# Edge lists loaded in pieces and tables built first; no meeting of the engines between the experts and the query loop

## The chip, the core and the metric

The kernel runs on one core of a Trainium2 chip. The core has five engines with a queue of instructions each: TensorE (PE in the profile), VectorE (DVE), ScalarE (ACT), GpSimd (POOL) and SyncE (SP), which here only issues transfers. Engines wait for each other on semaphores. The metric is the device time of one execution in microseconds, lower is better.

## The reference, cut to what matters

A graph of 3125 nodes with 256 features and 53125 edges, sorted by destination, goes through two layers. Layer 0 adds a weighted sum over the edges, a linear attention and a mixture of eight experts; layer 1 adds a second sum over the edges, a second linear attention with a feed-forward part, and slice attention.

```
edge_index = jnp.stack([src, dst])
xn = _layernorm(x, axis=-1)
x = x + _L0_gnn_ref(xn, src, dst, edge_weight, ...) + _L0_mix_ref(xn[None], ...)[0]
x = x + _L0_ffn_ref(_layernorm(x, axis=-1)[None], ...)[0]
xn = _layernorm(x, axis=-1)
x = x + _L1_gnn_ref(xn, edge_index, ...) + _L1_mix_ref(xn[None], ...)[0]
x = x + _L1_ffn_ref(_layernorm(x, axis=-1)[None], ...)[0]
```

The sum over edges is `segment_sum(edge_vals[:, None] * X[edge_src], edge_dst)`.

## The kernel before

**Tiles.** The nodes lie in T = 25 tiles of TK = 125 rows; five tiles make a block, so that NB = 5 blocks of `X` are loaded and normalised. `X` (the stream), `XN` (its normalised form), `KQ` (keys and queries, transposed) and `HT` (the sum over the edges, transposed) stay in on-chip memory.

**Edges.** They are cut into 84 groups of 5 chunks of 128. For a chunk GpSimd gathers 128 rows of a table in DRAM with one indirect DMA (`fill`, L663) into a ring of 24 slots in layer 0 and 10 in layer 1; VectorE builds one-hot matrices (`one_hots`); TensorE multiplies them (`group`); VectorE adds the result into `HT` (`add`). Groups are spread over the other loops by lists: `K_GROUPS` names the steps of the key loop that have one, `Q_GROUPS` those of the query loop.

**Start.** SyncE loads the destination list, the source list and the weights of the edges (L551), 83 rows of 640 entries and a rest of 5 each, into `KQ`, after VectorE has filled rows 64 to 83 of all three with padding. Behind them, on the same queue, come the ten loads of `X`. VectorE takes block 0's statistics (`block_stats`, L1652 to L1660), then works the lists up (`indices`, L1602 to L1616), TensorE transposes them, and `tables` (L1621 to L1627) writes the index tables between blocks 1 and 2; `vectors` (L1632 to L1641) comes a block later. GpSimd computes the inverse roots of a block (L654), `block_bias` (L1667) the shifts, and ScalarE writes the 25 normalised tiles (`normed`, L1258). SyncE stores each finished block to the gather table in DRAM (L567). The first gather waits for all ten of these stores.

**Key loop.** Steps 0 to 26. In a step TensorE multiplies tile s-1 by the key and query weights (L757, `pb<-fsx,stg`), transposes tile s, does a group if it is due, and transposes the keys and queries of tile s-2; ScalarE copies, scales and takes exponentials (L1249, L1277, L1279), VectorE works on the softmax (L1701 to L1714). ScalarE comes to step 0 only after all 25 tiles are normalised.

**The meeting.** At the end of a phase each engine drains, adds one to the semaphore `phase`, and waits for `ended(i)`, which is the sum of `ENDS` up to i. `ENDS[3]` is 4: after the experts TensorE, ScalarE, VectorE and GpSimd all meet. GpSimd comes last: it clears `HT` (L718) and drains (L719). SyncE waits for `ended(3)` too, and then loads the weights of the next stage. Then comes the query loop (`q_step`), of the same form as the key loop; its first group is at step 5, where VectorE already waits for `t_clear`, the end of the clearing.

## Time and profile before

| | us |
|---|---|
| median of three runs (1599.17 to 1599.88) | 1599.66 |
| profiled execution, its own time | 1598.13 |
| profiled execution, span from first to last instruction | 1596.2 |
| TensorE busy | 1415.1 |
| VectorE busy | 893.6 |
| GpSimd busy | 925.2 |
| ScalarE busy | 538.7 |

The mean granted clock of TensorE is 0.967. In forty equal slices of the span TensorE's busy share is 9 tenths or more nearly everywhere; it is lower in the first three slices (0, 3 and 8 tenths), in two near the middle (slices 21 and 22, 8 and 9), in the four slices from 24 on, and near the end. The chain of waits that ended last shows only the last 44 us, so stretches are read by themselves.

### The profile page before, as it was taken

The numbers are of one execution on the slowest core, as the hardware profiler recorded it, in microseconds if no ns is written. First come the engines' busy times: TensorE is split into PE (matmuls) and PEld (weight loads), VectorE is DVE, ScalarE is ACT, GpSimd is POOL, SyncE is SP. The second block draws the span as 40 slices with busy tenths as digits, with TensorE's granted clock in tenths as the row PEclk, the third lists the DMA queues.
The fourth block names the chain that finished last, engine by engine and source line by source line (L and its number), as shares of the span: only waits on it lengthen the run. The fifth ranks groups of instructions, "written<-read, shape, count | busy, mean of one in ns | idle before, by whom it ended". The sixth has DMA issues, their size and how long they took to land. (4 is left out here: it accounts for less than half of the span.)

```text
span 1596.2 us, 26875 instructions
## 1 busy us (share of the span) xinstructions
PE 1415.1 (89%) x9242; PEld 1233.4 (77%) x9242; DVE 893.6 (56%) x2993; ACT 538.7 (34%) x1463; POOL 925.2 (58%) x1006
## 2 busy tenths in 40 slices
PE   0387799999999999999958979789999999999579
PEld 0266689999999999989845668588888888888357
DVE  0674466666666666666528864246555666556412
ACT  0452234434343443334414321013434334434210
POOL 1374476666667566765116657567777767676030
PEclk9999899999999999999989999699999999999869
DMA  3642332333233232322004323223332323232102
GB/s 90 181 151 67 97 90 80 94 89 94 77 90 90 87 89 77 104 77 82 8 10 131 109 80 106 80 83 90 87 89 84 95 78 90 87 89 82 32 7 74
DMA packets 64885, 135.52 MB, mean 85 GB/s; under 512 B 15996, under 2 KB 37108, under 8 KB 64750
## 3 DMA queue, kind: packets, MB, share of 16 engines
q0 software_dynamic: 39936, 109.11, 23.6%
q1 hardware_dynamic: 23612, 23.74, 4.9%
q8 instruction: 75, 1.23, 0.3%
q10 hardware_dynamic: 1202, 0.95, 0.2%
q14 instruction: 60, 0.49, 0.1%
HBM read 124.14 MB, written 9.60 MB: 84 GB/s over the span
## 5 line engine op out<-in xcount | busy, mean ns | idle before, releaser
L663 POOL DMA_INDIRECT big<-table,src_i x416 | 409.9, 985 | 181.0 <-issue 91.7
L663 POOL DMA_INDIRECT KQ<-table,src_i x416 | 397.1, 955 | 139.8 <-issue 109.4
L757 PE MATMUL pb<-stg,big 128*128 128x125 f32 x2400 | 314.5, 278 | 0.5 <-ACT stg L1249 0.5
L757 PEld LDWEIGHTS pb<-stg,big 128*128 128x128 f32 x2400 | 292.1, 193 | 6.4 <-issue 1.0
L1359 ACT ACTIVATE stg<-pb,vT 128x125 f32<-128x125 f32 x400 | 123.9, 362 | 284.0 <-PE pb L757 283.6
L757 PEld LDWEIGHTS pb<-onehot,big 128*128 128x128 f32 x1664 | 201.7, 194 | 16.8 <-DMA big<-table,src_i 7.5
L757 PE MATMUL pb<-onehot,big 128*128 128x96 f32 x1664 | 204.7, 277 | 6.1 <-DMA big<-table,src_i 5.4
L757 PEld LDWEIGHTS pb<-onehot,KQ 128*128 128x128 f32 x1664 | 198.3, 192 | 14.7 <-issue 11.3
L757 PE MATMUL pb<-big,stg 128*125 128x256 f32 x800 | 205.9, 380 | 0.4 <-ACT stg L1359 0.4
L757 PE MATMUL pb<-onehot,KQ 128*128 128x96 f32 x1664 | 198.1, 274 | 1.2 <-issue 0.6
L1885 DVE SCALAR_TENSOR_TENSOR X<-pb,rt,X 125x256 f32<-125x256 f32 x200 | 96.5, 483 | 166.3 <-PE pb L757 163.5
L757 PEld LDWEIGHTS pb<-big,stg 128*125 128x125 f32 x800 | 136.6, 188 | 13.6 <-ACT stg L1359 0.8
L1538 DVE TENSOR_SCALAR onehot<-iota,dst_r,w_e 128x96 f32<-128x96 f32 x416 | 110.9, 341 | 2.2 <-issue 1.3
L757 PE MATMUL pb<-WA,fsx 128*125 128x512 f32 x200 | 97.2, 610 | 1.4 <-ACT fsx L1249 1.4
L757 PE MATMUL pb<-big 128*125 128x256 f32 (+2 forms) x416 | 96.6, 383 | 0.0
L1552 DVE TENSOR_TENSOR HT<-HT,pb 128x192 f32 x168 | 58.4, 348 | 55.4 <-PE pb L757 54.7
L757 PEld LDWEIGHTS pb<-big 128*125 128x125 f32 (+1 forms) x416 | 77.3, 193 | 11.3 <-issue 0.9
L1541 DVE TENSOR_SCALAR onehot<-iota,dst_r 128x96 f32<-128x96 f32 x416 | 84.6, 279 | 0.3 <-issue 0.2
L761 PE MATMUL pb<-ident,stg 125*128 125x125 f32 (+3 forms) x264 | 53.1, 287 | 28.7 <-DVE stg L1522 9.7
L1441 ACT ACTIVATE big<-pb,small 128x125 f32<-128x125 f32 x200 | 59.5, 363 | 41.4 <-PE pb L757 41.1
L761 PEld LDWEIGHTS pb<-ident,stg 125*128 125x128 f32 (+3 forms) x264 | 36.4, 164 | 47.1 <-DVE stg L1522 19.0
L649 POOL TENSOR_TENSOR st<-st,neghalf 125x1 f32<-125x1 f32 x75 | 42.6, 573 | 47.8 <-DVE st L1517 46.7
(284 smaller groups left out, 1858.9 us busy)
## 6 DMA issues: line engine op xcount, KB each, us to landing
KQ<-table,src_i POOLq DMA_INDIRECT x416, 2.8
big<-table,src_i POOLq DMA_INDIRECT x416, 2.8
big<-in_L_ffn_w_dram SPq DMA_DIRECT2D x2, 2048.0 KB, 13.2
table<-tq SPq DMA_DIRECT2D x25, 125.0 KB
out_dram<-stg SPq DMA_DIRECT2D x25, 125.0 KB
X<-in_x_dram SPq DMA_DIRECT2D x5, 560.0 KB
table<-XN SPq DMA_DIRECT2D x5, 560.0 KB
stg<-in_L_mix_W_dram SPq DMA_DIRECT2D x2, 1024.0 KB, 5.2
```

What stands on the lines that cost most here:

```text
L649: nc.gpsimd.tensor_tensor(st_[:, 8:9], st_[:, 7:8], neghalf[:, 0:1], ALU.pow).then_inc(out.s, 1)
L663: nc.gpsimd.indirect_dma_start(out=rings[layer][i], out_offset=None, in_=table[layer], in_offset=bass.IndirectOffsetOnAxis(ap=src_i[:, c:c ...
L757: return pe.matmul(o, l, r, start=start, stop=stop, skip_group_check=True)
L761: return pe.transpose(o, i, ident[0:k, 0:k])
L1359: ins = nc.scalar.activation(m_gb[e % 2][:, a, :], bank(e % 2, 128, TK, a * TK), ACT.Gelu, bias=vT[:, b:b + 1])
L1441: ins = nc.scalar.activation(e_gb[:, a, :], bank(2 + (a // 2) % 2, 128, TK, (a % 2) * TK), ACT.Gelu, bias=bm[:, a:a + 1])
L1538: ins = v.tensor_scalar(onehot[:, g % 2, k, :], iota[:, :], dst_r[:, one(c)], w_e[:, one(c)], ALU.is_equal, ALU.mult)
L1541: ins = v.tensor_scalar(onehot[:, g % 2, k, :], iota[:, :], dst_r[:, one(c)], None, ALU.is_equal)
L1552: v.tensor_tensor(o, o, i, ALU.add)\
L1885: v.scalar_tensor_tensor(out=Xt, in0=bank(2 + e % 2, TK, D), scalar=rt[:, u, e:e + 1], in1=Xt, op0=ALU.mult, op1=ALU.add).then_inc(m_acc.s, 1)
```

## The change

1. **Pieces.** Each edge list is loaded as rows 0 to 63, 64 to 79 and 80 to 82, and the rest. Only the second piece waits for padding, and only for its own list's.
2. **Tables first.** VectorE does `indices` before the statistics of block 0, `tables` right after them, and `vectors` a block earlier.
3. **Normalising interleaved.** ScalarE normalises `K_LEAD` = 15 tiles, then two more ahead of each of the key loop's first five steps. The key loop's groups stand at steps 13, 16, 19, 22 and 25 in place of 10, 14, 18, 22 and 26.
4. **No meeting.** `ENDS[3]` is 3, GpSimd's drain after the clearing goes, and TensorE, ScalarE and VectorE no longer wait for `ended(3)`. TensorE waits for the experts' last results, and at step 5 for the last `t_x`. SyncE and GpSimd still wait for `ended(3)`.

```
-K_GROUPS = (10, 14, 18, 22, 26)
+K_GROUPS = (13, 16, 19, 22, 25)
+K_LEAD = 15
...
-        ENDS = (3, 3, 3, 4, 3, 3, 3, 4)
+        ENDS = (3, 3, 3, 3, 3, 3, 3, 4)
...
-            sp.wait_ge(*s_pad.done(1))
             at = FULL * GK * EC
-            for o, v in ((e_i[:, 1], dst), (e_i[:, 0], src), (e_f[:, 2], edge_weight)):
-                load(o[0:FULL], v[0:at].rearrange("(g k e) -> g k e", k=GK, e=EC), s_idx)
+            for i, (o, v) in enumerate(((e_i[:, 1], dst), (e_i[:, 0], src), (e_f[:, 2], edge_weight))):
+                vg = v[0:at].rearrange("(g k e) -> g k e", k=GK, e=EC)
+                for lo, hi in ((0, 64), (64, 80), (80, FULL)):
+                    if lo == 64:
+                        sp.wait_ge(*s_pad.done(i + 1))
+                    load(o[lo:hi], vg[lo:hi], s_idx)
                 load(o[FULL:NG, 0, 0:REST], v[at:E].rearrange("(a e) -> a e", a=1), s_idx)
...
             nc.gpsimd.memset(HT[:, :, :], 0.0).then_inc(t_clear.s, 1)
-            pool.drain().then_inc(phase, 1)
             pool.wait_ge(*ended(3))
...
             pe.drain().then_inc(phase, 1)
-            pe.wait_ge(*ended(3))
+            pe.wait_ge(*m_g.done(NE * T))
+            pe.wait_ge(*m_acc.done(NE * T))
...
                 if s == Q_GROUPS[0]:
+                    pe.wait_ge(*t_x.done(T))
                     left_out(1)
...
-            for t in range(T):
+            for t in range(K_LEAD):
                 normed(t)
...
             for s in range(T + 2):
+                for t in range(K_LEAD + 2 * s, min(K_LEAD + 2 * s + 2, T)):
+                    normed(t)
                 k_step(s, half(s), half(s - 1), half(s - 2))
...
             act.drain().then_inc(phase, 1)
-            act.wait_ge(*ended(3))
...
-            v.memset(e_i[64:NG, 0], 0)
-            v.memset(e_f[64:NG, 2], 0.0)
             v.memset(e_i[64:NG, 1], -1).then_inc(s_pad.s, 1)
+            v.memset(e_i[64:NG, 0], 0).then_inc(s_pad.s, 1)
+            v.memset(e_f[64:NG, 2], 0.0).then_inc(s_pad.s, 1)
...
-                dve.wait_ge(*s_idx.done(6))
+                dve.wait_ge(*s_idx.done(12))
...
             for b in range(NB):
+                if b == 0:
+                    indices()
                 block_stats(b)
                 if b == 0:
-                    indices()
+                    tables()
                 if b:
                     block_bias(b - 1)
                 if b == 1:
-                    tables()
-                if b == 2:
                     vectors()
...
             dve.drain().then_inc(phase, 1)
-            dve.wait_ge(*ended(3))
```

On SyncE, at the very start, the lists before are six loads ahead of `X`:

```order
L551 DMA KQ<-in_dst_dram 83x640
L551 DMA KQ<-in_dst_dram 1x5
L551 DMA KQ<-in_src_dram 83x640
L551 DMA KQ<-in_src_dram 1x5
L551 DMA KQ<-in_edge_weight_dram 83x640
L551 DMA KQ<-in_edge_weight_dram 1x5
L551 DMA X<-in_x_dram 112x5x256
```

On SyncE in the changed kernel, the same place from the second list on:

```order
L552 DMA KQ<-in_src_dram 64x640
L552 DMA KQ<-in_src_dram 16x640
L552 DMA KQ<-in_src_dram 3x640
L552 DMA KQ<-in_src_dram 1x5
L552 DMA KQ<-in_edge_weight_dram 64x640
L552 DMA KQ<-in_edge_weight_dram 16x640
L552 DMA KQ<-in_edge_weight_dram 3x640
L552 DMA KQ<-in_edge_weight_dram 1x5
L552 DMA X<-in_x_dram 112x5x256
```

Twelve loads now stand ahead of `X`, of 64, 16, 3 and 1 rows.

On ScalarE, where normalising (`XN<-X,NMR,LN`) goes over into the key loop, before:

```order
L1258 ACTIVATE XN<-X,NMR,LN 125x256 x25
L1249 ACTIVATE stg<-pb 128x250 x2
L1277 ACTIVATE stg<-pb,LN 125x128
L1279 ACTIVATE stg<-stg,LN 125x128
L1249 ACTIVATE stg<-pb 128x250
```

and in the changed kernel:

```order
L1263 ACTIVATE XN<-X,NMR,LN 125x256 x17
L1254 ACTIVATE stg<-pb 128x250
L1263 ACTIVATE XN<-X,NMR,LN 125x256 x2
L1254 ACTIVATE stg<-pb 128x250
L1282 ACTIVATE stg<-pb,LN 125x128
L1284 ACTIVATE stg<-stg,LN 125x128
L1263 ACTIVATE XN<-X,NMR,LN 125x256 x2
```

The loop's first copy comes after 17 tiles instead of 25; the other eight tiles stand two by two in the next four steps.

On VectorE, at the start, the changed kernel's order from the lists to the second block (the statistics of block 0 are the `BN_STATS` row ahead of `base`; before, they stood ahead of the row that is first here, and the `base` and `src_i` rows stood behind the second block's statistics):

```order
L1620 SCALAR_TENSOR_TENSOR KQ<-KQ,small 84x640
L1622 TENSOR_REDUCE x_left<-KQ 84x1
L1658 BN_STATS bs<-X 125x6 x5
L1661 BN_AGGR MV<-bs 125x2 x5
L1663 TENSOR_SCALAR LN<-MV 125x5
L1664 RECIPROCAL LN<-LN 125x5
L1665 TENSOR_TENSOR LN<-LN,MV 125x5
L1666 TENSOR_SCALAR LN<-LN 125x5
L1627 CAST base<-pb 1x84
L1630 CAST src_i<-pb 128x420
L1630 COPY dst_r<-pb 128x420
```

The same instructions stand there in another order; none is added or dropped.

## Rows read from the trace of the kernel before

**Rows 1.** The page: busy time of the engines; a DMA issue with its landing.
```profile
PE 1415.1 (89%) x9242; PEld 1233.4 (77%) x9242; DVE 893.6 (56%) x2993; ACT 538.7 (34%) x1463; POOL 925.2 (58%) x1006
...
stg<-in_L_mix_W_dram SPq DMA_DIRECT2D x2, 1024.0 KB, 5.2
```

**Rows 2.** Timeline of SyncE, the start: start us, us, what, count.
```profile
4.07 0.99 SPq L551 DMA_DIRECT2D KQ<-in_dst_dram  x2
5.11 11.29 SPq L551 DMA_DIRECT2D KQ<-in_src_dram  x2
...
22.82 18.75 SPq L551 DMA_DIRECT2D X<-in_x_dram  x10
```

**Rows 3.** Stretches: length, busy PE, PEld, DVE, ACT, POOL, clock, DMA share, GB/s.
```profile
15.00:20.00 5.00, 0.00 (x0) 0.00 (x0) 0.00 (x0) 0.00 (x0) 0.00 (x0) 1.00 0.07 25
...
75.00:80.00 5.00, 3.94 (x22) 2.75 (x20) 3.28 (x14) 3.13 (x10) 3.78 (x5) 1.00 1.10 359
```

**Rows 4.** Timeline, VectorE at the start; in brackets idle before it and its releaser.
```profile
40.10 1.73 DVE L1652 BATCH_NORM_STATS2 bs<-X 125x6 f32<-125x256 f32 x5 [35.47 <-DMA X<-in_x_dram]
...
43.17 0.82 DVE L1602 CAST KQ<-KQ 84x1280 f32<-84x1280 int32 x1
...
47.77 1.72 DVE L1652 BATCH_NORM_STATS2 bs<-X 125x6 f32<-125x256 f32 x5
...
63.14 0.16 DVE L1667 SCALAR_TENSOR_TENSOR NMR<-MV,LN 125x5 f32<-125x5 f32 x1
```

**Rows 5.** Timeline, from normalising to the key loop and the first gathers.
```profile
63.33 5.02 ACT L1258 ACTIVATE XN<-X,NMR,LN 125x256 f32<-125x256 f32 x10 [0.56 <-DVE NMR L1667]
...
68.67 2.07 PE L757 MATMUL pb<-fsx,stg 128*125 128x256 f32 x4 [10.77 <-ACT stg L1249]
...
74.51 1.16 POOL L663 DMA_INDIRECT KQ<-table,src_i  x1 [9.25 <-issue]
75.98 0.95 POOL L663 DMA_INDIRECT KQ<-table,src_i  x1 [0.30 <-issue]
```

**Rows 6.** Timeline of TensorE, steps of the key loop: 7, 8, 11, 15.
```profile
84.23 1.04 PE L757 MATMUL pb<-fsx,stg 128*125 128x256 f32 x4
...
86.31 1.03 PE L757 MATMUL pb<-fsx,stg 128*125 128x256 f32 x4
...
93.93 1.03 PE L757 MATMUL pb<-fsx,stg 128*125 128x256 f32 x4
...
102.98 1.03 PE L757 MATMUL pb<-fsx,stg 128*125 128x256 f32 x4
```

**Rows 7.** Timeline, from the end of the experts into the query loop.
```profile
820.32 3.38 PE L757 MATMUL pb<-WA,fsx 128*125 128x512 f32 x4 [0.47 <-ACT fsx L1249]
...
824.79 0.17 DVE L1869 TENSOR_SCALAR LN<-LN 125x3 f32<-125x3 f32 x1
...
825.84 5.48 POOL L718 MEMSET HT<- 128x6442 f32 x1
...
836.04 0.68 PE L761 MATMUL pb<-ident,XN 125*128 125x125 f32 x2 [12.34 <-POOLq L719]
...
837.24 3.78 PE L757 MATMUL pb<-WB,fsx 128*125 128x512 f32 x4 [0.52 <-ACT fsx L1249]
...
837.69 1.02 POOL L663 DMA_INDIRECT big<-table,src_i  x1 [6.37 <-issue]
...
841.87 1.98 PE L757 MATMUL pb<-WB,fsx 128*125 128x512 f32 x4 [0.47 <-ACT fsx L1249]
```

**Rows 8.** Timeline of TensorE, the first group of the query loop.
```profile
854.43 2.37 PE L757 MATMUL pb<-onehot,big 128*128 128x96 f32 x20
```

**Rows 9.** DMA issues of 831 to 856 us: count, median us from issue to landing.
```profile
big<-table,src_i POOLq DMA_INDIRECT x11, 8.7
```

**Rows 10.** Stretches around the meeting, columns as in Rows 3.
```profile
824.00:826.00 2.00, 0.00 (x0) 0.00 (x0) 0.89 (x5) 0.00 (x0) 0.96 (x2) 0.96 0.17 51
...
836.00:838.00 2.00, 1.44 (x3) 0.78 (x4) 0.00 (x0) 0.38 (x1) 0.31 (x1) 0.50 0.27 62
```

## The prediction

> **What bounds the kernel now.** I read the page first, then stretches of the span, then the timeline of each engine where TensorE is idle. TensorE is busy for 1415.1 us [rows 1] and almost without a break from the key loop on, so an edit is worth what it takes out of TensorE's idle stretches. The change works on two of them. The first is the start: TensorE's first matmul of the key loop begins at 68.67 us, and it had waited for ScalarE [rows 5]. Behind ScalarE stands VectorE, and behind VectorE a transfer: it sat idle for 35.47 us until block 0 of `X` had landed at 40.10 [rows 4]. The second is the meeting after the experts: TensorE idle for 12.34 us until GpSimd's drain ended [rows 7].
>
> **Pieces and tables first.** Why does `X` land at 40.10? From 15 to 20 us the DMA engines move 25 GB/s at a mean share of 0.07, one sixteenth; from 75 to 80 they move 359 GB/s [rows 3]. So the loads of 83 rows keep one engine of sixteen busy, and `X` queues behind them: its issue starts only at 22.82, since the queue stood full for most of the 11.29 us of the source list's pair [rows 2]. The lists are 249 rows of 2560 bytes, 637 KB, hence 25 us of one engine. In pieces of 64, 16 and 3 rows the busiest engine gets 4+1+1 rows of each list, 18 in all, 46 KB or 1.8 us. A rule of the Trainium skill, "DMA: Bandwidth & Descriptors", section "Why a DMA increments its semaphore by 16 and not by 1", says that a load runs on the largest number of engines up to 16 that divides its outermost dimension: 83 gives one, 64 and 16 give sixteen. The trace agrees as far as it goes (share 0.07); that 64 rows spread is a step of its own, and I take it because the kernel's stores of 112 rows and loads of 128 rows share the stretch with 359 GB/s [rows 3].
>
> When do the lists land? Twelve loads at the 0.5 us of the pair at 4.07 (0.99 for two) [rows 2] are 6 us; they start near 1 us and wait about a microsecond for padding, so the last is issued at 8. No row has the landing of so small a load: it is above zero and below the 5.2 us of a megabyte [rows 1]. I take 2, nearer to the small end, so the lists are there at 10 (8 to 13). VectorE then does the same work as from 40.10 on, lists first: 47.77 less 43.17 is 4.6 us for `indices`, so block 0's statistics begin at 14.6. `X` is issued from 8 on; a block is 640 KB, 1.8 us at 359 GB/s, so block 0 is there by about 12.5 and each later one sooner than VectorE's 4 us per block needs it. At the worst rate, a block in 5 us, block 0 comes at 15, and nothing is lost but half a microsecond. TensorE's transposes of the lists lie under block 0's statistics. From VectorE's start to the shift of block 3 before was 63.14 - 40.10 = 23.0 us [rows 4]; now 10 + 23.0 = 33.0. **The chain moves by 30.1 us** (27 to 32).
>
> **Interleaving.** Before, ten normed tiles (5.02 us) lay between that shift and the loop [rows 5]. Now two do, 1.0 us: **4.0 us more**. The other eight come back inside steps 1 to 4. In the first two of these TensorE is itself slow (2.07 us for four matmuls that later take 1.04 [rows 5, 6]), so ScalarE's 1.0 us lies beside it; in the other two ScalarE is close to full. Give back 0 to 4.0, taken 2.0.
>
> The store of the last block moves later relative to the loop: tile 24 is ready near 46, and the way from the last tile to the first gather was 74.51 - 68.35 = 6.2 us [rows 5], so gathers start near 52.5 and five of them (1.25 us apart) with their landing make group 0 ready near 61. The loop's pace is 2.08 us a step [rows 6], so step 13 comes near 62 to 64: no wait, with a margin of 1 to 3 us. That the first group moved from step 10 is what keeps this. Later groups need 6.25 us of gathers and stand three steps apart, 6.2 us and the group's own time.
>
> **Groups.** Four steps with a group took 102.98 - 93.93 = 9.05 us, 0.7 above four plain ones [rows 6]. The number of groups is the same. At three steps apart there is less slack between two groups; I bound this by nothing and by another 0.7 for each of four, 2.8, and take 1.0.
>
> The start thus gives 30.1 + 4.0 - 2.0 - 1.0 = **31.1 us** (25 to 35). Nothing between the key loop's end and the experts waits for a time of the clock's own: the contexts, the fold, and their weight loads are each released by the phase before.
>
> **No meeting.** TensorE's drain ends with its own last matmul, 820.32 + 3.38 = 823.7; the experts' sums that it waits for are older. So its first transposes start at 823.8 instead of 836.04: **12.2 us**. ScalarE is free, and VectorE is through with its own work at 824.96, before it has anything of the query loop to do. There is more: in the stretch 824 to 826 the granted clock is at 0.96, at 836 to 838 it is back at 0.50, the 1.2 GHz level, after 12 us of idleness [rows 10], and the first four wide matmuls take 3.78 us, the next 1.98 [rows 7]. Begun at 823.8 they run at 2.4 GHz: 1.8 us more, 14.0.
>
> What is late next? The first group, at 854.43 before [rows 8], would come at 840.4. Its one-hots wait for the clearing, which ends at 825.84 + 5.48 = 831.3 [rows 7], far ahead. Its rows are gathered: GpSimd, without the drain, begins between 831.6 (right behind the clearing) and 833, five gathers later it is 838 to 839. Landing took 8.7 us [rows 9], because SyncE's two megabytes of weights for the next stage were under way; these now start at 825.0 with the other three engines' drains, 11 us earlier, and are nearly through. So group 0 is ready near 841 to 842: it eats about 1 us of the 14. Were GpSimd truly occupied until the drain's end at 836, the first group would come near 844, and 10 us remain. **13 us** (10 to 14). In the loop behind, groups stand 7 to 8 us apart and gathers need 6.25, so nothing is added.
>
> **Sum.** 31.1 + 13 = 44.1. The profiled execution took 1598.13 us, so 1554.0; the median of the runs lies 1.5 above it, so **1555.5**. With the ends of both terms: 1549 to 1563.
>
> **Rivals.**
> (a) *The lists stay slow.* Pieces do not spread; 637 KB still pass one engine and land at about 39. VectorE begins its chain at 39 in place of 40.1, 1.1 us; interleaving gives its 2 to 3, the meeting 13: 17 us, 1582. For it: no row shows a load of 64 rows. Against it: loads of 112 and 128 rows reach 359 GB/s. The same page of the Trainium skill ("DMA: Bandwidth & Descriptors", section "Rules for kernel authors") advises against two transfers to disjoint halves of the partitions, since both use all sixteen engines anyway; by that rule pieces give nothing, and this rival's time results. The share of 0.07 says that this is not such a case.
> (b) *Gathers become late in the key loop.* The last store is now behind eight tiles that are slowed by the loop. If group 0 is ready at 68 and each of five groups waits for 6.25 us of gathers where 7 are available, 5 to 8 us of the start are given back: 1562.
> (c) *Slower.* TensorE's clock: with ScalarE's two extra tiles a step, TensorE works 1.8 us in 2.6 and the granted clock stays at 1.2 GHz through the key loop. Then a step costs 3.6 us of TensorE instead of 2.08, 27 steps 41 us, five groups 2.4 us each 12 more: 53 us, against 44 gained, 1609. It decides from about 23 of 27 steps at the low level on. Against it: at 75 to 80 TensorE is busy for 3.94 of 5 us at a clock of 1.00 [rows 3].
>
> **How the numbers follow.** Forecast as above 0.80, (a) 0.06, (b) 0.10, (c) 0.02; 0.02 for a saving that is found nowhere. The range takes the forecast's own bounds and (b), and a microsecond or two for what runs differ by: 1547 to 1566. A measurement of this kernel tells 0.2%, 3 us, from no change. Faster 0.97, same 0.01, slower 0.02.
>
> **What would show it.** `X`'s first statistics near 15 instead of 40.10; the key loop's first matmul near 34.5; the first gather near 52.5; group 0 of the key loop without a wait for a DMA; the loop as long as before to 3 us; the first transposes of the query loop with no gap behind the last wide matmuls of the experts, and four wide matmuls in 1.9 us; its first group 13 us nearer. Wrong it would be by lists that land after 13, by a DMA as releaser of group 0 in either loop, or by a low clock in the key loop.

## The result, and the profile after

| | before | after |
|---|---|---|
| median of the runs, us | 1599.77 (1599.17 to 1600.27, 4 runs) | 1560.00 (1555.39 to 1563.01, 4 runs) |
| profiled execution, us | 1598.13 | 1559.78 |
| its span, us | 1596.24 | 1558.04 |

The ratio is 0.9751, 95% interval 0.9735 to 0.9767: 39.8 us saved. Forecast were 1555.5 and a range of 1547 to 1566. The same kernel, run again later (the control, below), gave 1560.03. So the forecast was 4.5 us too low, and the rest of this document asks which step of it that was.

The two traces are best compared at places that every kernel passes. The table gives them from the timelines (us from the span's start), with two kernels of the experiments beside them.

| | before | after | control | bias loads behind `X` |
|---|---|---|---|---|
| VectorE starts on the lists | 43.17 | 13.29 | 12.53 | 10.67 |
| VectorE starts on block 0 of `X` | 40.10 | 19.55 | 18.46 | 15.28 |
| shift of block 3 | 63.14 | 38.10 | 36.99 | 33.60 |
| first matmul of the key loop | 68.67 | 39.79 | 38.68 | 35.28 |
| TensorE through with the key loop | 130.18 | 102.68 | 103.08 | 96.78 |
| ... with the experts | 823.75 | 796.68 | 796.10 | 790.60 |
| ... with the query loop | 947.42 | 907.15 | 907.46 | 903.22 |
| TensorE's last matmul ends | 1592.70 | 1551.88 | 1552.59 | 1548.32 |
| end of the span | 1596.24 | 1558.04 | 1556.12 | 1552.40 |

At the key loop's end 27.5 us are won, at the experts' end 27.1, at the query loop's 40.3, at the last matmul 40.8. So the start gave 27.5 (forecast 31.1), the middle 13.2 (forecast 13), and in this execution 2.6 us went behind the last matmul.

**The page after.** It answers to the first line of [rows 1]:

```profile
PE 1416.6 (91%) x9242; PEld 1234.8 (79%) x9242; DVE 894.3 (57%) x2993; ACT 539.2 (35%) x1463; POOL 926.9 (59%) x1006
```

TensorE's work is the same (1415.1 before); its share rose from 89 to 91%. What went is idleness.

**The start, VectorE's timeline** (start us, us, operation, in brackets the idle time before it and what ended it), against [rows 4]:

```profile
13.29 0.82 DVE L1608 CAST KQ<-KQ 84x1280 f32<-84x1280 int32 x1 [8.65 <-DMA KQ<-in_edge_weight_dram]
...
19.55 1.73 DVE L1658 BATCH_NORM_STATS2 bs<-X 125x6 f32<-125x256 f32 x5 [1.58 <-DMA X<-in_x_dram]
...
38.10 0.16 DVE L1673 SCALAR_TENSOR_TENSOR NMR<-MV,LN 125x5 f32<-125x5 f32 x1
```

The wait of 35.47 us is gone. Two waits took its place: the lists end one of 8.65 us at 13.29, where the forecast had 10, and `X` ends another at 19.55, where VectorE was forecast to start on it at 14.6 without waiting.

**Stretches at the start** (length, busy PE, PEld, DVE, ACT, POOL, granted clock, DMA share, GB/s), against [rows 3]:

```profile
10.00:12.00 2.00, 0.00 (x0) 0.00 (x0) 0.00 (x0) 0.09 (x1) 0.00 (x0) 1.00 0.51 143
12.00:14.00 2.00, 0.00 (x0) 0.00 (x0) 0.71 (x1) 0.00 (x0) 0.00 (x0) 1.00 1.02 275
14.00:16.00 2.00, 0.00 (x0) 0.00 (x0) 1.86 (x6) 0.00 (x0) 0.00 (x0) 1.00 1.09 228
```

The pieces did spread: nothing is left of the share of 0.07. But the engines are half idle until 12 us, and then move about 228 GB/s at a full share, where the forecast had 359.

**Into the key loop, TensorE's timeline**, against the second part of [rows 5] and [rows 6]; behind it GpSimd's first gather and TensorE's first group:

```profile
39.79 2.07 PE L760 MATMUL pb<-fsx,stg 128*125 128x256 f32 x4 [10.07 <-ACT stg L1254]
...
42.74 2.07 PE L760 MATMUL pb<-fsx,stg 128*125 128x256 f32 x4 [0.47 <-ACT stg L1254]
...
45.70 2.07 PE L760 MATMUL pb<-fsx,stg 128*125 128x256 f32 x4
```

```profile
56.48 1.16 POOL L667 DMA_INDIRECT KQ<-table,src_i  x1 [16.26 <-issue]
```

```profile
69.52 2.47 PE L760 MATMUL pb<-onehot,KQ 128*128 128x96 f32 x20 [0.23 <-DVE onehot L1544]
```

Three steps take 2.07 us for their four matmuls, where before the change it had been two. That is the low clock, though the view of stretches gives 1.00 there (from 43 to 45 us, for instance): the trace's first record of the clock stands at 48.8 us, and only a matmul's own length (0.63 us ahead of it, 0.38 behind it) shows what was granted earlier. The first group, 29.7 us behind the loop's first matmul, waits 0.23 us, for a one-hot and not for a transfer.

**Out of the experts, TensorE's timeline**, against [rows 7 and 8]; then GpSimd's, the issues of 798 to 825 us with the median landing, and the granted clock (seventh number) of three stretches:

```profile
793.02 3.62 PE L760 MATMUL pb<-WA,fsx 128*125 128x512 f32 x4 [0.47 <-ACT fsx L1254]
796.90 0.41 PE L764 MATMUL pb<-ident,XN 125*128 125x125 f32 x2 [0.26 <-issue]
797.77 1.98 PE L760 MATMUL pb<-WB,fsx 128*125 128x512 f32 x4 [0.47 <-ACT fsx L1254]
...
814.03 2.37 PE L760 MATMUL pb<-onehot,big 128*128 128x96 f32 x20
```

```profile
798.78 5.48 POOL L722 MEMSET HT<- 128x6442 f32 x1
804.41 1.02 POOL L667 DMA_INDIRECT big<-table,src_i  x1 [0.16 <-issue]
```

```profile
big<-table,src_i POOLq DMA_INDIRECT x17, 3.0
```

```profile
794.00:796.00 2.00, 2.00 (x4) 0.67 (x2) 0.00 (x0) 0.00 (x0) 0.00 (x0) 0.50 0.00 0
796.00:798.00 2.00, 1.27 (x4) 0.43 (x4) 1.16 (x5) 0.38 (x1) 0.02 (x1) 0.91 0.02 6
798.00:800.00 2.00, 1.97 (x6) 0.72 (x5) 0.15 (x1) 0.00 (x0) 2.00 (x2) 1.00 0.55 119
```

The wait of 12.34 us is 0.26. The first four wide matmuls take 1.98 us instead of 3.78. (The granted clock is at half, 0.50, under the experts' last four, and comes back to full during the transposes. It doesn't always: see experiment 10.) GpSimd gathers right behind its clearing, a gather lands in 3.0 us instead of 8.7, and the group waits for none of them.

**The end, VectorE's timeline** of the last output tiles:

```profile
1547.37 0.42 DVE L2099 TENSOR_TENSOR stg<-X,pb 125x256 f32<-125x256 f32 x1 [1.68 <-DMA out_dram<-stg]
1549.41 0.42 DVE L2099 TENSOR_TENSOR stg<-X,pb 125x256 f32<-125x256 f32 x1 [1.62 <-DMA out_dram<-stg]
```

Before, the same rows had `[1.30 <-PE pb L757]` and stood 1.73 us apart; here they stand 2.04 apart and wait for an output store. That is where the 2.6 us lie.

### The profile page after: what moved, and what is told of

It is laid out like the page before. It is cut to its first block and busy times, and to the rows that moved or that the text cites. A ratio compares the mean times of both kernels' runs of the same rounds, so it can differ in the third digit from the quotient of the medians.

```text
span 1558.0 us, 26881 instructions
## 1 busy us (share of the span) xinstructions
PE 1416.6 (91%) x9242; PEld 1234.8 (79%) x9242; DVE 894.3 (57%) x2993; ACT 539.2 (35%) x1463; POOL 926.9 (59%) x1006
## 5 line engine op out<-in xcount | busy, mean ns | idle before, releaser
L760 PEld LDWEIGHTS pb<-onehot,KQ 128*128 128x128 f32 x1664 | 198.0, 192 | 14.4 <-issue 11.3
L1447 ACT ACTIVATE big<-pb,small 128x125 f32<-128x125 f32 x200 | 59.6, 364 | 40.6 <-PE pb L760 40.3
```

Source lines behind the costliest of these rows:

```text
L760: return pe.matmul(o, l, r, start=start, stop=stop, skip_group_check=True)
L1447: ins = nc.scalar.activation(e_gb[:, a, :], bank(2 + (a // 2) % 2, 128, TK, (a % 2) * TK), ACT.Gelu, bias=bm[:, a:a + 1])
```

## The experiments

My theory, once both traces were read: the start fell short because of how `X` and the lists land, and not in the loop; the middle is the meeting alone; the loss at the end is no part of the change. The rivals stand with each run. Runs of one kernel spread over 2 to 8 us, so a difference of medians under some 3 us is weak by itself, and the timelines have to carry it. All kernels but the control are the changed kernel with one edit, or two. Medians are set against its 1560.0.

**1. Lists in one piece.**

```diff
-                for lo, hi in ((0, 64), (64, 80), (80, FULL)):
-                    if lo == 64:
-                        sp.wait_ge(*s_pad.done(i + 1))
+                for lo, hi in ((0, FULL),):
+                    sp.wait_ge(*s_pad.done(i + 1))
...
-                dve.wait_ge(*s_idx.done(12))
+                dve.wait_ge(*s_idx.done(6))
```

> The changed kernel with one thing undone: each list is loaded as one transfer of 83 rows again; the order of VectorE, the interleaving, the groups and the missing meeting stay. My theory (the pieces carry the start, because 83 rows pass one DMA engine): 249 rows of 2560 bytes pass one engine at 25 GB/s, the lists land near 38 and the first matmul of the key loop comes near 64, 25 us later than the 39.8 of the changed kernel; in all 1560 + 25 = 1585 us. Rival (the pieces change little, and what was won at the start came from having the lists and tables worked up first, and from the interleaving): below 5 us, 1560 to 1565. If it is 25 while the change won 28.9 at this place, the order and the interleaving are worth the other 4 together.

Measured: 1580.4 us (1576.7 to 1581.8), 20.4 more. VectorE's timeline:

```profile
37.21 0.83 DVE L1607 CAST KQ<-KQ 84x1280 f32<-84x1280 int32 x1 [32.57 <-DMA KQ<-in_edge_weight_dram]
...
41.82 1.72 DVE L1657 BATCH_NORM_STATS2 bs<-X 125x6 f32<-125x256 f32 x5
```

The expectation was 25 more. The lists land 23.9 us later; the key loop begins at 62.02, 22.2 later, since the wait for `X` (1.58) is gone with it, and ends at 123.50, 20.8 later, since the granted clock came up sooner behind the loop's start. So three quarters of the start (20.8 of 27.5) are the pieces. That one engine carries 83 rows is shown too, by the records of the semaphore that a load counts up. The six loads of this kernel's lists leave 12 increments, two each: one right behind the issue, and one when the data has landed. In the changed kernel a list's pieces of 64 and 16 rows leave 16 each. The rule that I had weighed as a rival (the Trainium skill, "DMA: Bandwidth & Descriptors", "Rules for kernel authors": transfers to disjoint halves of the partitions are not worth it) would have made this edit free. By the row it costs 20 us; the same page's rule on how many engines a load runs on is the one that agrees.

**2. Statistics first.** The old order of VectorE.

```diff
-                if b == 0:
-                    indices()
                 block_stats(b)
                 if b == 0:
-                    tables()
+                    indices()
                 if b:
                     block_bias(b - 1)
                 if b == 1:
+                    tables()
+                if b == 2:
                     vectors()
```

> The changed kernel with VectorE's old order at the start: the lists are worked up behind the statistics of block 0, the tables behind those of block 1, the vectors behind those of block 2. Pieces, interleaving, groups and the missing meeting stay. My theory: VectorE has the same instructions ahead of the shift of block 3 in either order, and since the lists land (13.2) before block 0 of X (near 19), putting them first fills 4.6 us in which VectorE would wait for X. With the old order VectorE starts at about 19 instead of 13.3, so the shift of block 3 comes 4 to 6 us later, near 43, and the time is 1564 to 1566. Rival (the order is worth nothing, since X's later blocks set VectorE's pace, or TensorE is late with the copies of the lists anyway): the shift of block 3 stays within 1 us of 38.1, and so does the end.

Measured: 1564.3 us (1560.6 to 1567.8), 4.3 more. VectorE's timeline:

```profile
18.45 1.73 DVE L1658 BATCH_NORM_STATS2 bs<-X 125x6 f32<-125x256 f32 x5 [13.81 <-DMA X<-in_x_dram]
...
21.52 0.82 DVE L1608 CAST KQ<-KQ 84x1280 f32<-84x1280 int32 x1
```

The shift of block 3 comes at 41.49 instead of 38.10, although `X` was there 1.1 us sooner; counted from VectorE's start on `X` it is 23.0 us instead of 18.6, and the key loop ends 4.0 us later. As expected: "tables first" fills the wait for `X` with some 4.5 us of other work.

**3. No interleaving.**

```diff
-K_LEAD = 15
+K_LEAD = 25
```

> The changed kernel with all 25 tiles normalised ahead of the key loop again (the lead is 25 instead of 15); the groups stay behind steps 13, 16, 19, 22, 25. My theory: ten tiles of 0.5 us instead of two stand ahead of the first copy, so the first matmul of the key loop comes 4.0 us later (near 43.8 instead of 39.8); of that 2 us come back inside the loop, because the eight tiles no longer slow its first steps: the loop's end is 2 us later, 1562. Rival A: nothing comes back, 1564. Rival B: ScalarE's two extra tiles in the steps at the low clock cost as much as they save, and the loop's end does not move: 1560. The length of the loop tells: 62.9 in the changed kernel, 61.5 in the one before.

Measured: 1566.1 us (1564.6 to 1567.6), 6.1 more. ScalarE's timeline:

```profile
36.37 5.02 ACT L1263 ACTIVATE XN<-X,NMR,LN 125x256 f32<-125x256 f32 x10 [0.56 <-DVE NMR L1673]
41.29 0.36 ACT L1254 ACTIVATE stg<-pb 128x250 f32<-128x250 f32 x1
```

`X` had come 1.9 us sooner in this execution (17.65 instead of 19.55), which hides part of the effect in the bare times; counted from the shift of block 3, the first matmul follows after 41.70 - 36.18 = 5.5 us instead of 1.7, and the loop is as long, 62.88 us against 62.89, with the clock coming up at the same distance from its start (8.8 and 9.0 us). So interleaving gives its 3.8 us and the loop takes nothing back: rival A. The other 2.3 us between the medians are not explained by it. In the profiled execution the query loop took 2.0 us longer (112.45 instead of 110.47), with a stretch at the low clock (row below: granted 0.52 at 815 to 818, where the changed kernel has 1.00). My edit doesn't touch that loop, and experiment 6 has such a stretch as well (0.55 at 807 to 810).

```profile
815.00:818.00 3.00, 3.00 (x9) 1.74 (x8) 2.71 (x10) 1.16 (x4) 2.26 (x3) 0.52 0.31 90
```

**4. The meeting back.**

```diff
-        ENDS = (3, 3, 3, 3, 3, 3, 3, 4)
+        ENDS = (3, 3, 3, 4, 3, 3, 3, 4)
...
+            pool.drain().then_inc(phase, 1)
...
-            pe.wait_ge(*m_g.done(NE * T))
-            pe.wait_ge(*m_acc.done(NE * T))
+            pe.wait_ge(*ended(3))
...
+            act.wait_ge(*ended(3))
...
+            dve.wait_ge(*ended(3))
```

> The changed kernel with the meeting behind the experts back: GpSimd drains behind the clearing and counts into the phase, and TensorE, ScalarE and VectorE wait for all four. The start is that of the changed kernel. My theory (the middle is worth 13.2 us by itself, of which 12.3 is the wait for GpSimd's drain and the rest the granted clock after it): TensorE idles for about 12 us behind the experts, its granted clock there falls to 0.50, the first four wide matmuls take near 3.8 us instead of 1.98, the first group comes 13 us later and the time is 1560 + 13 = 1573. Rival (the wait is in part bought back, since work that stands behind it has slack, as gathers and the transfers of the next stage's weights): the end moves by under 9 us, 1569 or less.

Measured: 1574.6 us (1572.7 to 1576.1), 14.6 more; between the profiled executions 12.9. TensorE's timeline, and the gathers' landing:

```profile
807.62 0.68 PE L765 MATMUL pb<-ident,XN 125*128 125x125 f32 x2 [12.34 <-POOLq L723]
...
808.82 3.55 PE L761 MATMUL pb<-WB,fsx 128*125 128x512 f32 x4 [0.52 <-ACT fsx L1253]
...
825.77 2.37 PE L761 MATMUL pb<-onehot,big 128*128 128x96 f32 x20
```

```profile
big<-table,src_i POOLq DMA_INDIRECT x10, 10.0
```

The start of this execution was 1.35 us ahead; with that, the first group is 11.7 + 1.35 = 13.1 us later. Wait, slow matmuls and the late landing of the gathers are all back. The middle's term stands by itself.

**5. Groups at their old places.**

```diff
-K_GROUPS = (13, 16, 19, 22, 25)
+K_GROUPS = (10, 14, 18, 22, 26)
```

> The changed kernel with the groups of the key loop at their old places, behind steps 10, 14, 18, 22 and 26 instead of 13, 16, 19, 22 and 25. My theory: the first gather starts at 56.5 in the changed kernel, 16.7 us behind the loop's first matmul, where it was 5.8 in the kernel before; so group 0 cannot be ready before 68, and behind step 10 (near 63) TensorE waits 4 to 6 us for a transfer; of the later groups none waits. The loop is 3 to 6 us longer: 1563 to 1566. Rival (GpSimd's gathers are early enough, and the groups stand where they stand without effect): loop as long to 1 us, 1560.

Measured: 1563.3 us (1561.5 to 1567.3), 3.3 more. TensorE's timeline of the first group:

```profile
64.33 0.66 PE L760 MATMUL pb<-onehot,KQ 128*128 128x96 f32 x4 [0.64 <-DVE onehot L1544]
65.22 0.69 PE L760 MATMUL pb<-onehot,KQ 128*128 128x96 f32 x4 [0.24 <-DMA KQ<-table,src_i]
66.49 1.93 PE L760 MATMUL pb<-onehot,KQ 128*128 128x96 f32 x8 [0.58 <-DMA KQ<-table,src_i]
68.73 1.17 PE L760 MATMUL pb<-onehot,KQ 128*128 128x96 f32 x4 [0.31 <-DMA KQ<-table,src_i]
```

The gathers are late there, as they would be without the move, but the waits for them sum to 1.1 us, not the 4 to 6 that I expected: TensorE takes each gather's matmuls as it lands. The loop is 4.4 us longer in this execution, the slowest of the four. The granted clock is at half from 66.6 to 73.5 us, which doubles the time of eight matmuls (1.93), so the profile shows 1.1 us for the late gathers and leaves the rest with the clock. Experiment 10 returns to that.

**6. Bias loads behind `X`.** ScalarE's queue carries, at 6.6 to 7.6 us, three loads onto `rows`, of 125 rows of 1 KB. Here SyncE issues them behind `X`.

```diff
-            for i, v in enumerate((b0g, bout0, gout0)):
-                load(rows[:, i, :], every(v, TK))
...
                     load(X[lo:hi, b * BT:(b + 1) * BT, :], xr[b, lo:hi], s_x[b])
+            for i, v in enumerate((b0g, bout0, gout0)):
+                load(rows[:, i, :], every(v, TK), s_rows)
```

(VectorE's scaling of `rows` stands behind its last block, and waits for them.)

> The changed kernel with three bias loads of 125 rows (onto rows) taken from ScalarE's queue at the start and put on SyncE's queue behind the loads of X; nothing is left out. In the changed kernel the lists land at 13.2, of which the last is a rest of 20 bytes on DMA engine 0 (the other engines are through by 11.1), and block 0 of X lands about 19 instead of 12.5. My theory (loads of 125 rows keep few DMA engines busy, and these are also the ones on which a small list load goes; the landing that VectorE waits for is set by them): the lists land 1 to 3 us earlier, VectorE starts them at 10.5 to 12.5 instead of 13.3, and the shift of block 3 moves with it: 1557 to 1559. Rival (the 3.3 us come from the number of small loads and their issue, or from X's own rate of 220 GB/s, which these loads do not change): start within 0.5 us of that of the changed kernel, 1560.

Measured: 1554.0 us (1551.4 to 1556.0), 6.0 less, the largest gain of any edit here, and more than expected. VectorE's timeline, and one of the stretches shown of the changed kernel:

```profile
10.67 0.82 DVE L1609 CAST KQ<-KQ 84x1280 f32<-84x1280 int32 x1 [6.03 <-DMA KQ<-in_edge_weight_dram]
...
15.28 1.72 DVE L1658 BATCH_NORM_STATS2 bs<-X 125x6 f32<-125x256 f32 x5
```

```profile
10.00:12.00 2.00, 0.00 (x0) 0.00 (x0) 1.26 (x4) 0.00 (x0) 0.00 (x0) 1.00 1.03 260
```

VectorE no longer waits for `X`, and the engines move 260 GB/s between 10 and 12, where they moved 143. The packet records of the two traces show who was in the way (packets of 1 KB or more that start in each microsecond, SyncE's queue and ScalarE's):

```
us from    8    9   10   11   12   13   14
changed kernel
 SyncE    63   25   35   92  236  202  171
 ScalarE 118   83   78   72   50   49   36
bias loads behind X
 SyncE    62  154  291  216  233  234  238
 ScalarE 117   18    0    0    0    0    0
```

From 9 us on ScalarE's packets are those of the three loads (the 18 left in the second trace belong to other loads). They last until past 16, at some 80 a microsecond or fewer, where SyncE alone carries some 230, and SyncE does not reach that before 12. By the rule of the Trainium skill ("DMA: Bandwidth & Descriptors", "Why a DMA increments its semaphore by 16 and not by 1") 125 rows run on 5 engines; the rates agree (80 of 230 to 290 is about a third). The records of the semaphores show the five. In this experiment, where the three loads count up a semaphore of their own, each leaves one increment right behind its issue and five more as its data lands. Block 0 of `X` comes as two loads, of 112 and 13 rows, which leave 16 and 14 increments:

```
increments for block 0 of X, us     the 1st    the 2nd to 20th    the last ten
changed kernel                      9.42       12.92 to 15.10     16.33 to 19.42
bias loads behind X                 8.45       11.54 to 12.70     12.74 to 13.52
```

In the changed kernel the last ten, five engines for each of the two loads, come behind a gap, and they come while ScalarE's loads end. All seven other executions that keep the lists in pieces and the bias loads in ScalarE's queue show the same late ten; the two with the edit don't. So a block of `X` is spread over all engines and is through only when the busy ones are. Why the other engines got no more of `X` between 9 and 12 is argued, not shown: SyncE takes 14.4 us to issue the ten loads of `X` in the changed kernel and 8.4 here, from the same moment (7.5), so it seems to be held up with the busy engines. My expectation had put the effect on the lists. Their landing did come 2.6 us sooner, but VectorE started on them between 10.1 and 13.3 in the seven executions that load and work them up alike, without this edit; `X` is what the edit moves: in those seven VectorE always waited for it, until 17.65 to 20.12.

Of the 6.0 us the key loop's start shows 4.5 (35.28 against 39.79). Another 1.4 are in the key loop, where the clock came up 4.0 us behind the start and not 9.0. Experiment 1 has that without this edit (3.9), and experiment 9 doesn't have it with the edit (9.4), so it is luck of the execution.

**7. Output stores in two pieces.**

```diff
-                sp.dma_start(out[cols(2 * j + u), :], h_obb[u]).then_inc(h_st[u].s, 16)
+                for lo, hi in ((0, 112), (112, TK)):
+                    sp.dma_start(out[(2 * j + u) * TK + lo:(2 * j + u) * TK + hi, :],
+                                 h_obb[u][lo:hi]).then_inc(h_st[u].s, 16)
```

> The changed kernel with each output store of 125 rows made as two, of 112 and of 13 rows; nothing else. In the changed kernel the last eight stores land 1 us later behind their issue than in the kernel before (3.57 instead of 2.58 us), VectorE waits for them (1.6 us a tile), and 2.7 of the 44 us that the milestones had gained are lost there. My theory (a store of 125 rows goes over few DMA engines, and one slow among them holds the two buffers back): stores land faster, the output loop's period goes from 2.05 to 1.73 us or below, and the time falls by 2.5 to 5 us, to 1555 to 1557.5, with runs that differ less. Rival (the period is TensorE's or VectorE's own and the later landing is only a symptom; or two issues per tile cost SyncE more than they give): 1560, or up to 2 us above.

Measured: 1557.6 us (1556.4 to 1559.4), 2.4 less; the ranges overlap. VectorE's timeline, one tile in the middle and the last:

```profile
1525.11 0.42 DVE L2104 TENSOR_TENSOR stg<-X,pb 125x256 f32<-125x256 f32 x1 [2.45 <-DMA out_dram<-stg]
...
1551.85 0.42 DVE L2104 TENSOR_TENSOR stg<-X,pb 125x256 f32<-125x256 f32 x1 [1.30 <-PE pb L765]
```

From TensorE's last drain but one (1465.74 in both kernels) to the span's end it is 88.9 us, where the changed kernel had 92.3. The kernel before and the control, whose stores kept their pace without the edit, had 89.5; the other experiments lie between 90.0 and 92.8. So the edit is worth 0.6 us in a good execution and up to 3.9 in the others. The last tiles wait for TensorE, 1.73 us apart; one store in the middle was still late, and VectorE caught up behind it. The records of the semaphores bear my theory out: a store of 125 rows ends in five parts. For the last store of the changed kernel, issued at 1554.04, four are there at 1556.31 to 1556.65 and the fifth at 1557.64. In the control, issued at 1553.13, all five come within 1555.44 to 1555.72. One part of five is late, and the buffer waits for it.

**8. GpSimd's drain kept, nobody waits for it.**

```diff
             nc.gpsimd.memset(HT[:, :, :], 0.0).then_inc(t_clear.s, 1)
+            pool.drain()
```

> The changed kernel with GpSimd's drain behind the clearing kept, but nobody waiting for it. It tells apart what in the old meeting cost the time: being waited for, or occupying GpSimd. In the kernel before the clearing ended at 831.32 and the drain at 835.99, 4.7 us later, and the first gather followed at 837.69; in the changed kernel the first gather follows the clearing at once (804.41 behind 804.26). My theory (the drain holds GpSimd's queue for 4 to 7 us, but the gathers have slack until group 0): TensorE does not wait at the transposes, the first gather is 4 to 7 us later, and group 0 of the query loop comes 0 to 4 us later, since its rows were there only shortly before it; 1560 to 1564. Rival A: the drain costs GpSimd nothing by itself, gathers and time as in the changed kernel. Rival B: the gathers lie fully on the path, the whole 4.7 to 7 us are lost, 1565 to 1567.

Measured: 1561.5 us (1560.5 to 1562.6), 1.5 more, which the medians alone would not show. GpSimd's timeline, then TensorE's:

```profile
798.64 5.48 POOL L722 MEMSET HT<- 128x6442 f32 x1
810.43 1.08 POOL L667 DMA_INDIRECT big<-table,src_i  x1 [6.31 <-DVE small L1942]
```

```profile
813.95 0.58 PE L761 MATMUL pb<-onehot,big 128*128 128x96 f32 x4
814.90 0.69 PE L761 MATMUL pb<-onehot,big 128*128 128x96 f32 x4 [0.36 <-DMA big<-table,src_i]
816.18 0.69 PE L761 MATMUL pb<-onehot,big 128*128 128x96 f32 x4 [0.59 <-DMA big<-table,src_i]
817.45 0.69 PE L761 MATMUL pb<-onehot,big 128*128 128x96 f32 x4 [0.58 <-DMA big<-table,src_i]
818.70 0.69 PE L761 MATMUL pb<-onehot,big 128*128 128x96 f32 x4 [0.57 <-DMA big<-table,src_i]
...
824.48 2.37 PE L761 MATMUL pb<-onehot,big 128*128 128x96 f32 x20
```

The drain holds GpSimd's queue for 6 us in which it does nothing. The first group begins on time and then waits for one gather after the other: it takes 5.4 us instead of 2.4, and the second comes 3.0 us later. By the end of the query loop it is 3.1 us, by the medians 1.5. So of the 13 us some 1.5 to 3 are due to the drain being gone, and the other 10 to 11.5 to nobody waiting for it. The forecast had this case as its lower end (10 us if GpSimd is occupied).

**9. Both edits that helped**, 6 and 7 together (the diffs as above), and **10. the control**, the changed kernel as it is.

> The changed kernel with both of the edits that helped alone: the three bias loads of 125 rows put behind X (alone: 1554.0 against 1560.0), and each output store of 125 rows made as 112 and 13 rows (alone: 1557.6). My theory (they act at two ends of the program, and neither end covers the other): the gains add, 1560.0 - 6.0 - 2.4 = 1551.6, with the start as in the first (lists near 10.7, first matmul of the key loop near 35.3) and an output loop of 1.73 us a tile. Rival (the end of the output loop is set by something that takes back what a better start gives, as in the bias experiment, whose last stores took 4.7 us where 3.6 were usual only at its very end): 1553 to 1554.

> The changed kernel once more, as it is, as a control beside the combined edits: how much of a difference between two kernels of this study is the launch and not the edit. In the profiled executions so far that load the lists in the same way the lists were there at 13.3, 10.1, 11.7, 10.5, 13.0 and 11.3. If the landing varies by launch, this one lies between 10 and 13.5 again, its block 0 of X near 18 to 20, and the time is 1557 to 1562. If instead the 13.3 of the first execution was of the kernel, it is 13 again.

Measured: 1553.3 us (1552.2 to 1555.1, 5 runs), 0.9705 of before (0.9692 to 0.9718), and 1560.0 for the control (1558.6 to 1564.0, 5 runs). The combination beats both kernels, but the gains don't add to the expected 1551.6; between it and experiment 6 alone (1554.0) these runs don't decide. Its start is as good (lists 10.49, first matmul 35.11) and its output loop takes 1.73 us a tile. What it lost in its profiled execution is in the key loop, which took 65.6 us against 61.5 in experiment 6, with the same instructions in it: the clock came up 9.4 us behind the start instead of 4.0, and it fell to half again from 65.0 to 71.9. The rival's place, the end, was not it; the last stores of experiment 6, which the expectation has at 4.7 us, landed 2.9 us behind their issue. TensorE's timeline of the combination:

```profile
64.97 4.56 PE L768 MATMUL pb<-onehot,KQ 128*128 128x96 f32 x20 [0.19 <-DVE onehot L1550]
```

and the same group in the control:

```profile
67.39 4.58 PE L760 MATMUL pb<-onehot,KQ 128*128 128x96 f32 x20 [0.21 <-DVE onehot L1544]
```

with the stretch behind it in the changed kernel's first execution and in the control:

```profile
68.00:74.00 6.00, 5.17 (x35) 4.38 (x35) 5.49 (x21) 1.97 (x6) 4.71 (x5) 1.00 0.57 174
```

```profile
68.00:74.00 6.00, 6.00 (x26) 5.52 (x26) 3.58 (x13) 1.04 (x3) 4.48 (x6) 0.50 0.36 106
```

One kernel, two executions: in one the granted clock stays at full, 2.4 GHz, through the first group, in the other it is at 1.2 GHz. The control's landing (12.5) is one more value in the spread of 10.1 to 13.3.

Its output stores kept their pace, as before the change, so the 2.6 us at the end of the first execution don't come from the code alone. Whether the change makes late stores more frequent is not shown: from TensorE's last drain but one, five of the nine executions without experiment 7's edit took 91.4 to 92.8 us, and of the kernel before there is one trace.

The control shows a second piece of luck, behind the experts:

```profile
797.43 3.78 PE L760 MATMUL pb<-WB,fsx 128*125 128x512 f32 x4 [0.47 <-ACT fsx L1254]
```

The first wide matmuls of the query loop take 3.78 us here, as before the change, although nobody met: the clock, at half under the experts' last matmuls, stayed there until 801.1 us, where in the first execution it was full again at 796.3. It stayed low there in experiments 5 and 9 too, and came back early in the other experiments without the meeting.

## Why the prediction was right or wrong

**Direction, mechanism and size of the whole**: right, in range, 4.5 us too low. Of these the start is 3.6 and the end 2.4; the middle (0.2) and the step from the profiled execution to the median, which was 0.2 us and not 1.5, go the other way.

**The step that failed: the landing of block 0 of `X`, "by about 12.5", or 15 "at the worst rate".** It was there at 19.55. I had the rate from a stretch in which stores and loads of later stages share the engines (359 GB/s), and the start from SyncE's issue. The row shows 228 GB/s, and the packets show that `X` began in earnest only at 12, because ScalarE's three loads of 125 rows, which the change does not touch and the sum does not hold, occupy five of the engines. VectorE reached the statistics of block 0 5 us late, so the chain moved by 25.0, not 30.1. The lists came 3.3 us late as well (13.3, outside 8 to 13 and so one of the forecast's own signs of being wrong), but `X` would have cost the 5 us without that: in experiment 5 the lists were there at 10.5, and VectorE waited for `X` until 20.12. Experiment 6 is the proof by repair: without these loads block 0 has landed at 13.52, VectorE starts on it at 15.28, and the shift of block 3 comes at 33.60, close to the forecast's 33.0. The 1.0 us from 12.5 to 13.52 is what the rate and the issue had wrong; the other 5.9 are the three loads (4.0 to 6.5 in the seven other executions with these loads in front).

**Interleaving, 4.0 less 2.0.** The 4.0 were 3.8. The 2.0 given back were nothing (experiment 3: the loop 62.88 and 62.89 us long, with the clock coming up equally late).

**Groups, 1.0.** In themselves nothing: in experiment 6, with interleaving and new groups, the loop takes 61.50 us, before it took 61.51. In the changed kernel's profile it took 1.4 more, and that is the third step at 2.07 us: the granted clock rose later behind the loop's start. Where its first record stands 3.9 to 4.6 us behind the start (before, experiments 1 and 6) the loop takes 61.5 us; where it stands 8.8 to 9.1 behind (the changed kernel, experiments 3, 4 and 8) it takes 62.9. What sets that moment is open, so this 1.4 is no part of the change that anyone could count on. So the start is 25.0 + 3.8 - 1.4 = 27.5 (unrounded).

**Group 0 of the key loop, step 13.** Right in kind: no wait for a DMA, with gathers from 56.5, 4.0 behind the forecast, where the first matmul was 5.3 behind (39.79 for 34.5). The experiment with the old places shows the waits that the move avoids, 1.1 us, much less than the full lateness of the gathers.

**No meeting, 13 us.** Measured 13.2: 12.1 of the wait, 1.8 of the clock, and 0.7 or so given back. The forecast took it from the wait's releaser and the clearing's end, and both held; experiment 4 gives it alone, experiment 8 splits it. The 1.8 were luck in part: the forecast had the wide matmuls at 2.4 GHz because TensorE would not have been idle, but the clock was at half already under the experts' last matmuls, and in the control and experiments 5 and 9 it was still there when they ran.

**Rivals.** (a) would have been 1582; the run that makes it true, experiment 1, gave 1580.4. (b) did not occur. (c) did not occur as priced, over the whole loop; but a piece of it did, in four of eleven executions of the changed kernel and its variants: a few microseconds at 0.50 around the first group, in which it takes 4.6 us instead of 2.5. I had ruled the low clock out from one stretch at 1.00; that stretch showed that the clock can be full there, not that it always is.

**The sum.** With the measured terms it is 1598.1 - 27.5 - 13.2 = 1557.4 for the profiled execution, and the other 2.4 us stand behind the last matmul. A slip that changed nothing: the ends "1549 to 1563" leave out the 1.5 us that the forecast itself has between the profiled execution and the median; with them they are 1551 to 1565, still inside the range.

## What to carry to other kernels

A transfer moved early meets others that were early already. Before a landing is forecast, list every load that is in flight at that time on every queue, with its number of rows; one whose rows have no large divisor up to 16 occupies few engines for long, and others wait behind it. Moving three such loads, which nobody needed yet, gave 4 to 6 us (4.5 at the key loop's start), as much as the interleaving (3.8) or the order of the tables (4.0). And a phase meeting costs twice where it ends in a drain: those who wait lose its time, and the engine that drains can't issue what the next phase needs.

## What the runs showed of the hardware that was not expected

- **GpSimd's drain.** With it the first gather follows the clearing after 6.31 us, without it after 0.16.
- **Late gathers cost less than their lateness.** Where gathers are late, TensorE takes the matmuls of each as it lands, and the waits are 0.24 to 0.59 us apiece, in sum 1.1 us in experiment 5 and 2.1 in experiment 8. There the first gather came 6.0 us later, and the group ended 3.0 later.
- **The granted clock at the same place differs between executions.** At the first group of the key loop it was full in the changed kernel's first execution and in experiments 1, 3, 4, 6, 7 and 8, and fell to half in 2, 5, 9 and the control. In the four microseconds from the group's eve into it TensorE was busy for 0.54 and 1.77 us of two in the first execution (66 to 70, clock 1.00) and for 0.53 and 1.79 in the control (64 to 68, clock 1.00 and then 0.82 on its way to 0.50). What decides it stays open.
- **Output stores of 125 rows** landed 2.6 us behind their issue in the kernel before and in the control, and the last seven 3.5 to 3.6 in the changed kernel's first execution, with the same code. There, in the last stores, four of the five parts were through in time and one came 1 us behind them. In two pieces the last stores held nobody back.
